# The bias of the value projection: from one VectorE operation to a ScalarE copy and a GpSimd addition

### What does this kernel compute?

```python
q  = (layernorm(x) @ Wq + bq)                     # 16 heads of 16
kv = (ctx @ Wkv + bkv)                            # k, v: 375 rows a batch
scores = einsum('bhqd,bhkd->bhqk', q, k) / 4
attn = softmax(scores, axis=2)                    # over the queries
x = x + tanh(g_xattn) * (einsum('bhqk,bhkd->bhqd', attn, v) @ Wo + bo)
y = layernorm(x)
x = x + tanh(g_ffn) * (shared_expert(y) + top2_of_8_experts(y))
```

### What does the change do?

ScalarE copies each part of the value projection out of PSUM (`copy_v`, signal `v_raw`); GpSimd then adds the bias to `V` in place in SBUF (`add_bv`, signal `v_sb`). TensorE's waits for a free bank `J` go by `v_raw`; GpSimd's `scale_v` still goes by `v_sb`. VectorE's `add_bv` goes away. In the lead-in step (b = -1) ScalarE's copies of the transposed x and of the values are in the order shown.

```diff
@@ TensorE: project_k
-                wait(pe, v_sb, 2 * b - 1 + g)
+                wait(pe, v_raw, 2 * b - 1 + g)
@@ TensorE: project_o, last batches
-                    pe.wait_ge(v_sb, 2 * B)
+                    pe.wait_ge(v_raw, 2 * B)
@@ TensorE: logits, b == 0
-                    pe.wait_ge(v_sb, 2 * B - 1)
+                    pe.wait_ge(v_raw, 2 * B - 1)
@@ ScalarE
+            def copy_v(b, tiles, at):
+                act.wait_ge(v_ps, 2 * b + tiles[0] // 2 + 1)
+                wait(act, vs_ready, KT * (b - 1))
+                nc.scalar.activation(V[b % 2][:, tiles[0]:tiles[-1] + 1, :], at[0:KR, 0:len(tiles) * E].rearrange("k (a e) -> k a e", a=len(tiles)),
+                                     ACT.Copy).then_inc(v_raw, 1)
@@ ScalarE: step
                 if has(b):
                     exps(b, 0)
+                    copy_v(b, (2,), J[0])
...
                 if has(b):
                     exps(b, 2)
-                if has(b + 2):
+                if b == -1:
+                    copy_xnT(1)
+                if has(nxt):
+                    copy_v(nxt, (0, 1), J[2])
+                if b >= 0 and has(b + 2):
                     copy_xnT(b + 2)
@@ VectorE
-            def add_bv(b, tiles, at):
-                dve.wait_ge(v_ps, 2 * b + tiles[0] // 2 + 1)
-                wait(dve, vs_ready, KT * (b - 1))
-                nc.vector.tensor_tensor(V[b % 2][:, tiles[0]:tiles[-1] + 1, :], at[0:KR, 0:len(tiles) * E].rearrange("k (a e) -> k a e", a=len(tiles)),
-                                        bvb.unsqueeze(1).to_broadcast([KR, len(tiles), E]), ALU.add).then_inc(v_sb, 1)
@@ VectorE: step
-                if has(b):
-                    add_bv(b, (2,), J[0])
...
-                if has(b + 1):
-                    add_bv(b + 1, (0, 1), J[2])
@@ GpSimd
+            def add_bv(b, tiles):
+                pool.wait_ge(v_raw, 2 * b + tiles[0] // 2 + 1)
+                v = V[b % 2][:, tiles[0]:tiles[-1] + 1, :]
+                nc.gpsimd.tensor_tensor(v, v, bvb.unsqueeze(1).to_broadcast([KR, len(tiles), E]), ALU.add).then_inc(v_sb, 1)
@@ GpSimd: step
+                if has(b):
+                    add_bv(b, (0, 1))
                 if has(b - 1):
                     scale_v(b - 1, 2)
...
                 if has(b):
+                    add_bv(b, (2,))
                     scale_v(b, 0)
                     fold_sums(b, 1)
```

More of the change, by code:

```diff
@@ L234, in build @@
         k_ps, k_sb, v_ps, v_sb = sem("k_ps"), sem("k_sb"), sem("v_ps"), sem("v_sb")
+        v_raw = sem("v_raw")
         qk_done, maxa_done, maxb_done, sub_done = sem("qk_done"), sem("maxa_done"), sem("maxb_done"), sem("sub_done")
```

### Where does the old version spend its time?

The page is one execution under the profiler, slowest core; times in us unless marked ns, Lnnn a source line. Parts: engine busy times, 40 slices in busy tenths (PEclk is TensorE's granted clock), DMA queues, the critical chain, the costliest instruction groups (busy, mean ns, idle before and its releaser), DMA issues.

```text
span 622.2 us, 15477 instructions
## 1 busy us (share of the span) xinstructions
PE 591.9 (95%) x5160; PEld 490.2 (79%) x5161; DVE 281.5 (45%) x584; ACT 330.9 (53%) x1309; POOL 238.7 (38%) x327
## 2 busy tenths in 40 slices
PE   3788999999999999999999999999999999999997
PEld 2556666666666667788888999999999999999886
DVE  1799999999999999836010000000000000000244
ACT  1578888888888888445214334333333433333320
POOL 3366877777777766647710000000000000000574
PEclk9899999999999999799999999999999999999999
DMA  7523244444445540068537654555555555550353
GB/s 213 143 87 129 93 143 144 143 152 145 143 153 154 162 155 10 10 207 307 181 106 212 190 178 169 177 173 186 201 181 177 173 173 176 189 198 33 97 154 116
DMA packets 53637, 95.41 MB, mean 153 GB/s; under 512 B 8837, under 2 KB 40018, under 8 KB 48978
## 3 DMA queue, kind: packets, MB, share of 16 engines
q1 hardware_dynamic: 49888, 87.04, 42.8%
q0 software_dynamic: 2880, 7.34, 3.8%
q10 hardware_dynamic: 818, 0.36, 0.2%
HBM read 67.96 MB, written 26.77 MB: 152 GB/s over the span
## 4 chain that ended last, share of the span: by engine, by line
PE 49%; POOL 5%; issue 2%; DMA 2%; DVE 0%; SPq 0%; POOLq 0%
PE bank L640 20%; PE bank L653 19%; POOL slots_d L1183 5%; PE bank L502 5%; PE bank L511 4%; DMA work<-slots_d 1%; PE bank L616 1%; PE bank L420 0%; DMA slots_d<-xn,slot_i 0%; PE bank L491 0%; SPq L346 0%; PE bank L481 0%; PE bank L440 0%; PE bank L526 0%; DVE work L969 0%
## 5 line engine op out<-in xcount | busy, mean ns | idle before, releaser
L706 ACT ACTIVATE W<-bank,work 125x112 f32<-125x112 f32 x384 | 129.6, 363 | 34.5 <-DVE work L865 34.5
L1192 POOL DMA_INDIRECT W<-y_d,scf x28 | 26.9, 962 | 273.5 <-DMA y_d<-work 265.3
L640 PE MATMUL bank<-work,W 128*128 128x128 f32 x1120 | 130.8, 275 | 0.0
L640 PEld LDWEIGHTS bank<-work,W 128*128 128x128 f32 x1120 | 127.9, 192 | 0.1
L653 PE MATMUL bank<-W,work 128*128 x560 | 126.5, 380 | 0.0
L1057 DVE TENSOR_TENSOR work<-bank,b_s 128x256 f32<-128x256 f32 x35 | 14.9, 425 | 239.6 <-PE bank L653 239.6
L808 ACT ACTIVATE work<-bank,b_s 128x128 f32<-128x128 f32 x280 | 79.8, 368 | 74.0 <-PE bank L640 74.0
L653 PEld LDWEIGHTS bank<-W,work 128*128 128x128 f32 x560 | 104.0, 191 | 12.6
L706 ACT ACTIVATION_READ_ACCUMULATOR W<-bank,work 125x1 f32 x384 | 82.7, 215 | 0.0
L800 ACT ACTIVATE work<-bank 128x256 f32<-128x256 f32 x35 | 13.5, 384 | 95.7 <-PE bank L616 95.7
L1122 POOL TENSOR_TENSOR W<-W,work 125x128 f32<-125x128 f32 x96 | 37.0, 406 | 65.1 <-DVE work L879 65.0
(11 more groups left out here) (113 smaller groups left out, 688.1 us busy)
## 6 DMA issues: line engine op xcount, KB each, us to landing
W<-in_w SPq DMA_DIRECT2D x35, 1024.0 KB, 4.7
slots_d<-W SPq DMA_DIRECT2D x7, 1408.0 KB, 7.2
W<-in_w SPq DMA_DIRECT2D x32, 256.0 KB, 4.3
W<-in_ctxT SPq DMA_DIRECT2D x16, 375.0 KB, 3.3
slots_d<-W SPq DMA_DIRECT2D x3, 1536.0 KB, 8.5
work<-slots_d SPq DMA_DIRECT2D x35, 128.0 KB, 2.0
y_d<-work SPq DMA_DIRECT2D x35, 128.0 KB, 1.7
WS<-in_ws SPq DMA_DIRECT2D x4, 512.0 KB, 5.2
```

Of the source, the lines that this page charges most:

```text
L640: last = mm(Hp[par][:, f // 4, (f % 4) * P:(f % 4 + 1) * P], W1[par][:, c * FF + f * P:c * FF + (f + 1) * P], xT[par][:, c, :], start=(c = ...
L706: last = nc.scalar.activation(prob[n % PRING][:, h, :], S[:, h // 4, (h % 4) * TQ:(h % 4 + 1) * TQ], ACT.Exp, bias=mx[n % 2][:, h:h + 1], ...
```

### How long did it take before?

| what | value |
| --- | --- |
| median of 3 runs | 621.4 us (621.21 to 622.72) |
| profiled execution, its own time | 624.09 us |
| its span | 622.2 us |
| from 60 to 210 us (attention, 150 us): TensorE busy | 145.45 us |
| the same stretch: ScalarE busy | 133.95 us |
| the same stretch: VectorE busy | 141.46 us |
| the same stretch: GpSimd busy | 112.84 us |
| granted TensorE clock in the stretch | 1.00 |

### Faster or slower?

Run time stayed within half a per cent, down by 0.49%.

The changed kernel takes 619.31 us, median of 11 runs (617.86 to 621.83), against 622.57 us (621.21 to 625.06, 11 runs) of the kernel before. The ratio is 0.9951, its 95% interval 0.9935 to 0.9968: faster by 0.5%, some 3.05 us (0.0049 x 622.57); the two medians are 3.26 us apart. The profiled execution took 621.83 us, with a span of 620.0 us; it happens to be the slowest of the eleven.

A forecast was written before the change was run, and what follows sets the result against it. The prediction took a ring of TensorE, VectorE and ScalarE to bound the attention stage, with TensorE almost without room beside it; 0.25 less about 0.05 us a batch, times 16, gave 3.2 us less: 618.2 us, range 616.2 to 622.3 us.

The forecast's parts named there:

- TensorE's 0.25 us wait for the residual would vanish: Attention, third tile's value projection: without the 0.63 us addition the residual starts about 0.5 us sooner; at most 4.0 us gained.
- 0.25 us less some 0.05 us a batch: Attention, each batch: 0.25 us wait gone, less perhaps 0.05 us as the next key projection waits for ScalarE's second copy.
- VectorE's other freed time is not on the ring: Attention, VectorE: time freed beyond the wait for the residual was to bring nothing.
- Sixteen batches, and everything behind the stage follows: Whole attention stage: the gain per batch times 16 makes 3.2 us less, and everything behind starts sooner by as much.
- ScalarE has room: Attention, ScalarE: copies of 0.75 and 0.42 us fall in its 1.11 and 0.49 us waits for maxima; the second fits closely.
- GpSimd has room: Attention, GpSimd: about 2.0 us of additions a batch fit, as its scaling of the values idles 3.5 us a batch.
- The way to the other side: Second tile: 0.42 us copy and wake-up outlast the 0.49 us gap, exponentials 0.3 us late, about 623 us; slower given 0.12.

### Why the prediction came out right, and where a step of it did not

The main cause of the 3.05 us: VectorE's 0.63 us addition of the bias to two tiles stood ahead of the residual, and TensorE waited for the residual once a batch. With that addition alone moved to ScalarE and GpSimd the kernel took 0.9954 of the time before (0.9935 to 0.9973) and a batch 14.38 us in place of 14.57 us; with the addition of the third tile alone moved it took 0.9992 (0.9974 to 1.001), and a batch 14.57 us. The ring below is the round of TensorE's scores of a tile, VectorE's maxima, ScalarE's eight exponentials and the next tile's scores.

- *TensorE's 0.25 us wait for the residual would vanish.* It did: the residual ends 0.33 us before the value projection that had waited for it begins (111.07 and 111.40), and the step from a batch's first scores to its second fell from 4.86 to 4.68 us.
- *0.25 us less some 0.05 us a batch.* The size was right, 0.19 us; the reason given for the 0.05 us was not, so that this term came out is luck. It was to be the key projection's wait for ScalarE's copy of tile 2. That wait came (0.17 us), but it took the place of a wait for the exponentials: with tile 2 left on VectorE it was absent, and a batch took 14.38 us all the same. What kept the gain below 0.25 us is the ring. In the changed kernel it takes 1.82 us from a tile's scores to its first exponential (110.43 to 112.25) and 2.86 us from there to the next scores (115.11), 4.68 us in all; the step behind it took 4.67 us before and after.
- *VectorE's other freed time is not on the ring.* A little of it was. With the residual merely put ahead of the addition, which stayed on VectorE, a batch took 14.43 us; the last 0.05 us came only with the addition gone, since the maxima then start 1.10 us after the scores and not 1.16 us. As a whole that kernel was no faster than the one before (1.001, 0.9992 to 1.0027), at a lower mean granted clock of TensorE (0.989 against 0.994); why the clock was lower is open.
- *Sixteen batches, and everything behind the stage follows.* The full 0.19 us is seen in twelve, 2.3 us, and 0.5 us more in two others: 2.8 us where the prediction had 3.2 us. In the first two a fall of TensorE's clock, which comes at different places in the two profiles, hides what the change does. Behind the second scores of the last batch the two profiles take about as long as each other, 375.6 and 375.2 us.
- *ScalarE has room.* It did, just: the 0.49 us gap ahead of the second tile's exponentials is filled, and they start no later after their scores (1.82 us, 115.11 to 116.93; before 1.83 us, 115.31 to 117.14); in one batch of the profile they came 2.10 us after them (143.87 to 145.97). The copies take 0.64 and 0.42 us, for an estimate of 0.75 and 0.42 us, which went by a copy that adds a bias as well. The Trainium skill, "ScalarE: Activation LUTs", section "What ACT_TABLE_LOAD costs", has 186 ns and 0.833 ns a column for an ACTIVATE whose scale and bias are immediates, which as an estimate makes 0.61 and 0.40 us; the trace is 4 to 5% above it.
- *GpSimd has room.* It did: without its additions a batch took 14.37 us, with them 14.38 us.
- *The way to the other side*, a copy that outlasts its gap and delays the exponentials in each batch, did not come about.

The Trainium skill, "Perfetto Trace Analysis", section "Identifying the Most-Contended Engine", says to find the engine of the highest occupancy and to optimize it first; TensorE it judges by other figures than its busy time. VectorE was busy 141.46 of 150 us here, and taking 0.36 us a batch from it, in the wrong place, gave nothing (0.9992, interval 0.9974 to 1.001). In this stage what counted was the dependency: which operation stands ahead of the one that is waited for.

### What carries over to other kernels?

Where three engines are each busy for some nine tenths of the time (here 97, 94 and 89%), look for the wait that comes back once in each turn, and ask what stands directly ahead of the instruction that ends it; here moving that one operation (0.63 us) shortened a batch by 0.19 us, and moving another of 0.36 us from the same engine did not shorten it. The gain is capped by the next limit, and a step of the same loop that is already at that limit can show it beforehand (4.67 us here). A new wait in the trace need cost nothing when it stands where the engine would have waited for something later anyway: the key projection's 0.17 us took the place of 0.20 us at the next scores.

### What did the runs show of the hardware?

The scatter between executions of one kernel, some 4 us, went with the mean granted clock of TensorE. On one chip the kernel before took 620.74 us at 0.997 (median of 9), 622.16 us at 0.994 (11), and 623.67 us at 0.989 (6). In the profiles the clock falls to 0.50, the 1.2 GHz level, near the end of the attention, where TensorE runs the router's products of 8 columns between the scores: at about 254 us in the profile of the kernel before, at about 251 us in that of the changed one, and already before 246 us with the residual put first. Four of the six profiles also have a fall in the first two batches, to 0.50 from 26 to 28 us before the change and from 36 to 38 us in the other three. The Trainium skill, "TensorE: Matmul & The Clock Gate", section "What's actually happening", calls the number of matmuls that run at the low level at a kernel's start run-variable, different for the same kernel from run to run. The runs here agree in so far as the mean granted clock of one kernel went from 0.989 to 0.997 over 35 executions. The kernels with a shorter batch had the lower mean clocks: 0.9919 with tiles 0 and 1 alone moved, 0.9925 with the whole change less GpSimd's additions, 0.989 with the residual put first, against 0.9942 for the kernel before and 0.9947 with tile 2 alone moved; whether the one brings the other was not tried. So a difference of 0.2% between kernels is better read from the steps of the loop in the trace at full clock than from a few times.
